# Half of the block one-hots of a graph layer made on GpSimd between its gathers

**Trace summary.** How to read it: one execution, slowest core, us unless ns; L and a number is a source line. 1 busy time by engine, 2 the same in 40 slices (tenths; PEclk the granted TensorE clock), 3 DMA queues, 4 the chain that set the end, 5 groups by cost and what they waited for, 6 DMA issues and landing times. The chain is left out here.

```text
span 2143.3 us, 59455 instructions
## 1 busy us (share of the span) xinstructions
PE 1779.6 (83%) x15384; PEld 1592.0 (74%) x15384; DVE 1537.2 (72%) x4364; ACT 1021.5 (48%) x2996; POOL 1312.5 (61%) x1324
## 2 busy tenths in 40 slices
PE   6568888788778878778874599999999998799995
PEld 6556666666666666666662499999999998799995
DVE  6578778878887888887879655555545454688887
ACT  4323333333333333333332456666666666566665
POOL 6377777777777777777775447677776777000001
PEclk9689999999999999999996699999999999899997
DMA  6267666666666666666663678888887887899996
GB/s 181 85 167 189 178 181 183 179 178 184 187 180 181 182 182 182 179 177 179 177 170 104 210 233 264 260 274 265 269 261 249 260 270 242 254 288 287 285 290 191
DMA packets 533246, 452.12 MB, mean 211 GB/s; under 512 B 59035, under 2 KB 498295, under 8 KB 533152
## 3 DMA queue, kind: packets, MB, share of 16 engines
q1 hardware_dynamic: 374544, 260.16, 42.2%
q0 software_dynamic: 53312, 138.17, 20.7%
q10 hardware_dynamic: 105296, 52.84, 8.3%
HBM read 291.57 MB, written 159.37 MB: 210 GB/s over the span
## 5 line engine op out<-in xcount | busy, mean ns | idle before, releaser
L449 POOL DMA_INDIRECT whole<-q_tab,src_ti x784 | 783.8, 1000 | 267.4 <-issue 237.6
L473 POOL DMA_INDIRECT tab<-whole,row_at x392 | 410.6, 1048 | 201.5 <-issue 71.9
L1483 PE MATMUL m_ps<-ident,whole 128*128 128x128 f32 x1568 | 326.4, 291 | 203.4 <-DMA whole<-q_tab,src_ti 172.9
L1483 PEld LDWEIGHTS m_ps<-ident,whole 128*128 128x128 f32 x1568 | 242.4, 195 | 245.4 <-DMA whole<-q_tab,src_ti 128.9
L1215 DVE TENSOR_SCALAR whole<-row_bc,node_id 128x768 f32<-128x768 uint8 x392 | 228.7, 626 | 267.1 <-DMA row_bc<-rel_tab 254.2
L702 ACT ACTIVATE m<-m_ps,bias 128x512 f32<-128x512 f32 x196 | 134.8, 688 | 461.1 <-PE m_ps L1484 459.1
L1484 PE MATMUL m_ps<-oh,win 128*128 128x128 f32 x1568 | 309.3, 280 | 0.0
L1081 DVE TENSOR_TENSOR_SCAN run<-row_bc,run,z_ps 128x512 f32<-128x512 uint8 x195 | 248.2, 1273 | 0.2 <-ACT z_ps L707 0.2
L1484 PEld LDWEIGHTS m_ps<-oh,win 128*128 128x128 f32 x1568 | 244.0, 196 | 0.0
L1278 DVE TENSOR_TENSOR whole<-iota_f,whole 128x256 f32<-128x256 f32 (+1 forms) x409 | 186.9, 457 | 58.7 <-PE z_ps L1601 31.5
L707 ACT ACTIVATE z_ps<-z_ps,bias 128x512 f32<-128x512 f32 x196 | 129.8, 662 | 193.8 <-PE z_ps L1496 193.8
(11 more groups left out here) (296 smaller groups left out, 3524.5 us busy)
## 6 DMA issues: line engine op xcount, KB each, us to landing
whole<-tab SPq DMA_DIRECT2D x409, 194.0 KB
win<-p_tab SPq DMA_DIRECT2D x784, 64.0 KB
seg_tab<-run_e ACTq DMA_DIRECT2D x196, 256.0 KB
win<-xw_tab SPq DMA_DIRECT2D x392, 128.0 KB
row_bc<-seg_row_tab SPq DMA_DIRECT2D x196, 128.0 KB
row_bc<-rel_tab SPq DMA_DIRECT2D x196, 96.0 KB
tab<-zeros SPq DMA_DIRECT2D x67, 200.0 KB
whole<-q_tab,src_ti POOLq DMA_INDIRECT x784
```

Of the source, the lines that this page charges most:

```text
L449: pool.indirect_dma_start(qg[:, g % RING, j, :], None, q_tab[:, :], IOA(ap=src_ti[:, t:t + 1], axis=0)).then_inc(q_ld[g % RING], 16)
L473: pool.indirect_dma_start(tab[:, :], IOA(ap=row_at[0:FR, k:k + 1], axis=0), fat[0:FR, k % RR, :], None).then_inc(fat_st[k // GK % RS], 16)
L1483: mm(m1_ps[:, s, c], lhsT=qg[:, r % RING, j, :], rhs=ident[:], start=True, stop=False)
```

**Starting point.**

| | before |
|---|---|
| median of 3 runs | 2145.0 us (2142.64 to 2145.64) |
| the profiled execution's own time | 2145.0 us |
| its span in the trace | 2143.3 us |
| TensorE busy | 1779.6 us (83%) |
| VectorE busy | 1537.2 us (72%) |
| ScalarE busy | 1021.5 us (48%) |
| GpSimd busy | 1312.5 us (61%) |
| gathers of the first layer, GpSimd | 784, 783.8 us busy |
| mean granted TensorE clock | 0.956 of full speed |

**Computes.**

```python
def layer0(x, src, dst):                       # 6250 x 128
    h = x @ W1 + b1
    e = concat([h[dst], h[src] - h[dst]])      # 100000 x 256
    m = relu(e @ W2 + b2)
    m = relu(m @ W3 + b3)
    return relu(segment_max(m, dst, 6250))
def layer1(x, src, dst, edge_weight):
    msgs = edge_weight[:, None] * x[dst]       # gathered by dst, summed by src
    AX = segment_sum(msgs, src, 6250)
    return AX @ W.T + b
x = layernorm(x + layer0(x, src, dst))
x = layernorm(x + layer1(x, src, dst, edge_weight))
```

**Patch.** GpSimd gets, between its rows of gathers, the block one-hots of tiles 2 and 3 of a group that is two groups back (`LATE`); VectorE keeps tiles 0 and 1. For the first 11 groups VectorE makes all four. The buffers of one-hots become three, TensorE waits for both makers, and GpSimd waits for a first product that is one group older before it gathers on (`STOCK` is 5 where `AHEAD` was 4).

```diff
+STOCK = 5
+HOTS = 3
...
-        blk_oh = sb("blk_oh", [P, 2, GT, NBK], BF)
+        blk_oh = sb("blk_oh", [P, HOTS, GT, NBK], BF)
...
+            def block_hot(g):
+                pool.wait_ge(slot_done, g - HOTS + 1)
+                for j in range(GT // 2, GT):
+                    last = nc.gpsimd.tensor_scalar(blk_oh[:, g % HOTS, j, :], iota_f[:, 0:NBK], blk_t[:, GT * g + j:GT * g + j + 1], None, ALU.is_equal)
+                last.then_inc(blk_pool, 1)
 
             for g in range(G):
-                if g >= AHEAD:
-                    pool.wait_ge(m1_done, g - AHEAD + 1)
+                if g >= STOCK:
+                    pool.wait_ge(m1_done, g - STOCK + 1)
+                if g - LATE >= RING - 1:
+                    block_hot(g - LATE)
                 for j in range(GT):
                     t = GT * g + j
                     pool.indirect_dma_start(qg[:, g % RING, j, :], None, q_tab[:, :], IOA(ap=src_ti[:, t:t + 1], axis=0)).then_inc(q_ld[g % RING], 16)
 
+            for g in range(G - LATE, G):
+                block_hot(g)
...
             def block_hot(i, r):
-                s = r % 2
+                n = GT if isinstance(i, int) and grp(i, r, RING) < RING - 1 else GT // 2
                 if old(i, r - 2, RING):
                     dve.wait_ge(slot_ps, grp(i, r - 2, RING) + 1)
-                V.tensor_tensor(blk_oh[:, s, :, :], iota_f[:, 0:NBK].unsqueeze(1).to_broadcast([P, GT, NBK]),
-                                blk_t[:, ds(GT * grp(i, r, RING), GT)].unsqueeze(2).to_broadcast([P, GT, NBK]), ALU.is_equal).then_inc(blk_done, 1)
+                V.tensor_tensor(blk_oh[:, r % HOTS, 0:n, :], iota_f[:, 0:NBK].unsqueeze(1).to_broadcast([P, n, NBK]),
+                                blk_t[:, ds(GT * grp(i, r, RING), n)].unsqueeze(2).to_broadcast([P, n, NBK]), ALU.is_equal).then_inc(blk_done, 1)
...
             def slots(i, r):
                 s = r % 2
+                b = r % HOTS
                 pe.wait_ge(blk_done, grp(i, r, RING) + 1)
+                if not isinstance(i, int) or grp(i, r, RING) >= RING - 1:
+                    pe.wait_ge(blk_pool, grp(i, r, RING) + 2 - RING)
```

More of the change, by code:

```diff
@@ L333, in gnn_kernel @@
             sem, ("x1_sum", "var_done", "std_done", "rstd_done", "x1_done"))
-        x1_late = sem("x1_late")
+        x1_late, blk_pool = sem("x1_late"), sem("blk_pool")
         res_done = sem("res_done")
@@ L1007, in slots_of @@
                 dve.wait_ge(occ_ps, grp(i, r, RING) + 1)
-                V.tensor_tensor(picked[:, :, :], s_ps[:, s, 0:GT * NBK].rearrange("p (t b) -> p t b", b=NBK), blk_oh[:, s, :, :], ALU.mult).then_inc(slot_step, 1)
+                V.tensor_tensor(picked[:, :, :], s_ps[:, s, 0:GT * NBK].rearrange("p (t b) -> p t b", b=NBK), blk_oh[:, r % HOTS, :, :], ALU.mult).then_inc(slot_step, 1)
                 dve.wait_ge(slot_step, SLOT_STEPS * grp(i, r, RING) + SLOT_STEPS)
@@ L1452, in slots @@
                     pe.wait_ge(many_ev, grp(i, r - 2, RING) + 1)
-                by_chunk = blk_oh[:, s, :, :].rearrange("p (c t) b -> p t c b", t=CK)
-                flat = blk_oh[:, s, :, :].rearrange("p t b -> p (t b)")
+                by_chunk = blk_oh[:, b, :, :].rearrange("p (c t) b -> p t c b", t=CK)
+                flat = blk_oh[:, b, :, :].rearrange("p t b -> p (t b)")
                 occ = s_ps[:, s, 0:GT * NBK]
@@ L1461, in slots @@
                     for j in range(CK):
-                        mm(s_ps[0:NBK, s, MANY + c:MANY + c + 1], lhsT=blk_oh[:, s, CK * c + j, :], rhs=ones_b[:, 0:1], start=j == 0, stop=j == CK - 1)
+                        mm(s_ps[0:NBK, s, MANY + c:MANY + c + 1], lhsT=blk_oh[:, b, CK * c + j, :], rhs=ones_b[:, 0:1], start=j == 0, stop=j == CK - 1)
                 mm(occ, lhsT=after_b[:], rhs=flat, start=True, stop=False)
```

**Forecast.** The prediction took GpSimd's gathers with their issue gaps, 5.18 us a group, to bound the first loop. It summed 2,145 + 89 (new instructions) + 4 (loop end) = 2,238 us, range 2,180 to 2,285.

**Effect.** The edit cost 6.3% of the run time.

The changed kernel takes 2279.31 us (2274.9 to 2282.13, 8 runs) against 2143.43 us (2138.99 to 2147.87, 8 runs) of the kernel before, measured beside it. The ratio is 1.0634, with a 95% interval of 1.0619 to 1.0648: 136 us slower.

A forecast was written before the change was run, and what follows sets the result against it.

The forecast's parts named there:

- GpSimd paces the first loop: First layer, 540 to 1,100 us: GpSimd's gathers and issue gaps fill the 560 us, 5.18 us a group.
- VectorE's saving: First loop: halving VectorE's block one-hot saves perhaps 0.12 us a group, on an engine with slack, so worth nothing.
- the largest term: First loop: two new GpSimd instructions, 0.24 us each, 0.48 us a group for 185 groups, add 89 us.
- a term that was left out: Gaps of 0.305 us between GpSimd's gathers: hiding one a group would return 56 us; not counted in the likeliest case.
- The prediction's way to the other side: First loop: new instructions vanish in gather gaps, VectorE's 0.12 us x 185 shortens it: 2,123 us; faster by over 0.2%, chance 0.04.
- VectorE's contention with GpSimd: First loop: VectorE working beside GpSimd's new instructions may stretch them a little; no size given, not counted.
- The end of the loop: End of first loop: the last two groups' one-hots follow the last gather, so TensorE ends about 4 us later.

**Why the prediction was right, and where its size was off.**

The prediction said that GpSimd paces the first loop, that VectorE's saving is worth nothing, and that two more instructions a group on GpSimd lengthen every group: 2,238 us, 93 us more than before. Measured were 2279.3 us, 136 us more. The direction and the mechanism were right; the largest term, the time of the new instructions, was sized too small by over 40% (89 us where 153.2 were measured), and a term that was left out made up for a part of it.

**The cause.** GpSimd issues gathers back to back: before the change 433 of them with their issue gaps filled 560.6 of 560 us in the middle of the loop. With the change it does 378 gathers there. The two tensor_scalar of a group take 0.83 us on it, and the group grows from 5.18 to 5.93 us. Over the loop the new instructions and the idle time just ahead of them fill 159.3 us, and shorter gaps ahead of gathers give 25.7 back; the loop ends 135.5 us later, and the rest of the kernel takes 3.3 us less. With GpSimd's one-hots taken out again and everything else of the change kept, the kernel took 2140.3 us, 1.0004 of before; with one of the two left it took 2213.3 us, 72 us over the kernel before and about half of the loss; and with both kept but their result read by nobody (VectorE making the whole one-hot), and TensorE's wait for them kept, 2278.4 us.

**The step that failed** was the price of the new instruction. The prediction put 0.24 us on a tensor_scalar of 128x49, between an iota of 128x49 (173 ns) and the kernel's tensor_scalar of 128x128 (452 ns), 89 us in all. It measured 433 ns in the mean and 0.414 us of busy time each, 153.2 us in all. The iota reads no tensor, so its 173 ns says little of an instruction that does. And the time does not shrink in proportion to the columns: one comparison of 98 columns took 545 ns at the least and one of 49 took 411, which leaves about 0.28 us, by estimate, that each costs whatever its width. The operation counts too: the tensor_scalar of 128 columns that took 452 ns multiplies and adds, and is quicker than the comparison of 98. Writing fp32 instead of bf16 left the comparison at 430 ns. What the fixed part consists of stays open. The Trainium skill, GPSIMD Engine Reference, section Performance versus the Vector engine, has a GpSimd instruction pay, beside its elements, two software dispatches and a completion over all eight cores, and puts a tensor_tensor with two inputs at about 2.6 cycles an element. The trace agrees with a large fixed part, by estimate 0.28 us. The page's figure would be an estimated 2.2 ns an element at 1.2 GHz; the comparison here reads one tensor and a scalar for each partition and took 2.7 ns a column, and for it the measurement decides.

**The gap between gathers.** The prediction counted none of the 0.305 us gap as hidden, and named 56 us if one gap a group were. Over a third of one is: a gap of 0.30 us becomes 0.03 us ahead of the pair and 0.16 us behind it. The gathers' idle time falls by 25.7 us, and 6.1 us stand ahead of the pairs instead, so 19.6 us come back. This made up for a part of the 64 us by which the instructions were priced too low. The measured time lies 6 us below the upper end of the stated range, 2,285 us; without those 19.6 us it would have lain above it, by estimate, so that it fell inside owes something to luck.

**VectorE.** The prediction gave it a saving of 0.12 us a group on an engine with slack, worth nothing. Its instruction went from 338 to 235 ns, but its busy time over the whole span fell by 1.7 us alone, and the changed kernel and the one in which VectorE made the whole one-hot, with GpSimd's two unread and TensorE's wait kept, issued 378 and 379 gathers in the same 560 us. The prediction's way to the other side, in which the new instructions vanish in the gaps between gathers and VectorE's saving shortens the loop, fell with both: only 0.11 us of a gap takes up any of a pair's 0.83 us. VectorE's contention with GpSimd, which the prediction mentioned and did not price, is absent from the changed kernel (no one-hot of GpSimd takes over 450 ns). TensorE's wait is what keeps it out: with that wait removed and GpSimd's one-hots unread, they took up to 1,376 ns.

**The end of the loop.** The prediction added 4 us for the one-hots of the last two groups, made after the last gather. Beyond the time of these instructions themselves, which is in the 153.2 us, it is nearer 1.5 us: GpSimd's idle time between its last instruction of the loop and the next stage's first gather went from 16.5 to 18.0 us.

**The strongest rival seen in the result** was TensorE's wait for the late half of the one-hots, 149.8 us in the changed kernel. It fell: with that wait removed (nobody reads the late half, VectorE makes all) the kernel took 2315.0 us and not fewer than the changed kernel's 2279.3. Before the change TensorE stood for 172.9 us in front of a gather; after it, TensorE stands in front of a one-hot instead, and both are GpSimd's pace seen from another engine.

**What to carry to other kernels.**

Before work is moved, ask which engine is never idle except for its issue gaps. An engine that is only 61% busy over the span may be the one that paces a stage, and then nothing is small enough to give it: here 0.83 us a group on GpSimd bought a VectorE instruction that is 0.10 us shorter, on an engine with a fifth of slack. A wait that appears in the new profile in front of the moved work is not yet the cause; let the work go to a tile that nobody reads, take the wait out, and look at the time again. Look at the moved instruction's own duration too, since a wait that goes also changes what runs beside it.

Price an instruction on GpSimd by one of its own kind with a fixed part and a part for each column, from two widths, and not by scaling one row down.

**What was not expected of the hardware.**

**VectorE holds up GpSimd, and a wait can hide it.** With TensorE's wait removed, a tensor_scalar of 128x49 on GpSimd took up to 1,376 ns where it takes 411 at the least; most of the slow ones ran beside VectorE instructions with both operands in SBUF. With the wait back, all were between 416 and 448 ns, the instructions were busy for 152.4 us of the loop instead of 192.1, and the kernel took 2278.4 instead of 2315.0 us (7 of these 37 us lie already between the kernels before that ran beside the two). The Trainium skill, SBUF — State Buffer, section Who interferes with whom, says that a VectorE instruction with two SBUF inputs contends with a GpSimd instruction that reads SBUF. The trace agrees: of 91 pairs of such GpSimd instructions in the middle of the loop, 58 overlapped a VectorE instruction with two SBUF operands by more than 0.03 us and took up to 1.79 us, and 26 that overlapped neither one nor VectorE's tensor_scalar for `oh` took 0.82 or 0.83. It is not the whole of it: six pairs took 1.08 or 1.09 us mainly beside that tensor_scalar, which has one operand in SBUF besides its scalar, and why stays open.

**TensorE's granted clock.** In the middle of the first loop its mean was 1.00 before the change and 0.92 after it, so it was granted the lower of its levels, 1.2 instead of 2.4 GHz, for part of the stretch. TensorE was busy for 426.2 of the 560 us there, and stood for up to 1.9 us at a time in front of a one-hot; before the change it was busy for 450.6 us and stood for up to 1.9 us at a time in front of a gather or of `oh`, at a granted clock of 1.00. What brought the clock down is not shown. The product with `w3` then took 746 ns in the mean instead of 625. It cost nothing here, since GpSimd sets the pace.
